# The loop order of the output matmuls in a fused attention, feed-forward and state-space kernel

## The chip, the cores and the metric

The kernel runs on one core of a Trainium2 chip. The metric is the device time of one execution in microseconds (us). The kernel before took 2099.67 us, the median of three runs (2097.25 to 2102.4).

## The reference, cut to what matters

One layer of 4 sequences of 256 rows, 512 columns, in four stages: causal attention with an adapter, a masked dense layer, a state-space mixer, the masked dense layer again. The change is in the mixer. With 128 heads of 64 columns and 8 groups of 16 heads:

```
proj = input_states @ in_proj_w.T              # gate, x, B, C, dt
xBC  = silu(depthwise_conv4(xBC) + conv_b)
cum  = cumsum(dt * A)                          # per head, within a chunk
scores = (C . B) * exp(cum_i - cum_j) * dt_j   # for j <= i
y    = scores @ x + inter-chunk part + D * x
g    = y * silu(gate);  g = g * rsqrt(mean(g*g) + eps) * norm_w
out  = g @ out_w.T
```

The kernel computes it without chunks: since the decay from row j to row i is exp(cum_i - cum_j) over the whole sequence, y of a head is one causal 256x256 matrix (C.B times decay) times x scaled by dt. Of that matrix the three 128x128 blocks that are not above the diagonal are held.

## The kernel before, in words

The mixer walks over 8 groups, and in each over 8 pairs of heads: 64 pairs. A pair's 2 heads of 64 columns fill the 128 partitions of one tile, with time along the free axis (4 sequences b, 1024 columns). For each pair TensorE (PE) does, in an order written out by hand in `body`:

- two products of a 128x512 weight tile with the normalized input (x and gate of the next pair), in three passes of high and low parts: 48 matmuls of 128x512 (L143 to L145);
- four blocks of the output projection (`out_rows`, again L143 to L145): 24 matmuls;
- spreading the running sums of two heads over all partitions (`spread_cum`, L1699);
- y of this pair: `y_of_pair` (L1742 to L1757), the function that changes;
- turning x of the next pair (`turn_x`, L1710).

VectorE (DVE) does three of the four convolution taps (L1518), the causal minimum (L1542), the product of decay and C.B (`mix`, L1551), the scaling by dt (L1527), the sums of the output (L1564), and adds D*x to y (L1640). ScalarE (ACT) does the exponentials and the silus, GpSimd (POOL) the splits into high and low parts and the gating. All waits are on semaphores set by hand.

In `y_of_pair`, `half` picks a PSUM bank (4 or 5), and each bank holds two sequences b. The name `a` is the head of the pair: head 0 writes PSUM partitions 0 to 63, head 1 partitions 64 to 127. The weight that is loaded is `x_dt`, 128 rows by 64 columns, so head 0 uses the left 64 columns of the array and head 1 the right 64; below they are called the left and the right half of the array. The data that streams through is `m`, the head's decay matrix. For each (a, b) there are two matmuls, both in f32: one of 256 columns (L1753), then one of 128 columns (L1755) that accumulates onto a part of it. In the trace each of these f32 matmuls stands as two loads of weights and two matmuls. Only the last matmul of a half tells DVE that the bank is ready (`y_done`).

Of the kernel before, what the change touches and what calls it, by code (L numbers as in the profile page):

```python
# [52 lines left out]
def at_least(engine, semaphore, value):  # L53

    if isinstance(value, int) and value <= 0:
        return
    engine.wait_ge(semaphore, value)
# [924 lines left out]
def build_mixer(nc, sh, ins):  # L982
    with ExitStack() as ctx:
# [271 lines left out]
        def blocks(ap):  # L1255

            return ap.rearrange("p (a c) -> p a c", c=P)
# [410 lines left out]
        def _(pe):  # L1668
# [73 lines left out]
            def y_of_pair(g, k, first):  # L1742
                pair = PAIRS * g + k

                at_least(pe, y_skip, 2 * pair)
                pe.wait_ge(mixed, GHEADS * g + 2 * k + 2)
                pe.wait_ge(aux_free, x_ready(g, k, first))
                for half in range(2):
                    for b in (2 * half, 2 * half + 1):
                        for a in range(2):  # L1750
                            out = ps[64 * a:64 * a + 64, 4 + half, (b % 2) * T:(b % 2 + 1) * T]
                            m = blocks(decay[:, a, b, :])
                            pe.matmul(out.rearrange("p (a c) -> p a c", c=P),  # L1753
                                      x_dt[:, 2 * b, 64 * a:64 * a + 64], m[:, 0::2, :], start=True, stop=False)
                            last = pe.matmul(out[:, P:T], x_dt[:, 2 * b + 1, 64 * a:64 * a + 64], m[:, 1, :],  # L1755
                                             start=False, stop=True)
                    last.then_inc(y_done, 1)  # L1757

            def x_ready(g, k, first):

                if k == 0:
                    return LEAD_AUX if first else n_aux(g, AUX[0])
                return n_aux(g, ("x", k - 1, 1)) + 1
# [13 lines left out]
            def body(g, first, last):  # L1777
                if not first:
                    before[0] = ("conv", n_conv(g - 1, CONVS[-1]))
                for k in range(PAIRS):  # L1780
                    has_next = not (last and k == PAIRS - 1)
                    if k == 0:
                        spread_cum(g, k, 0, first)
                        out_with(g, k, (0, 1), first)
                    if has_next:
                        next_product(g, ("x", k + 1))
                    if k == 0:
                        b_dot_c(g)
                    if k == 1 and not first:
                        sum_squares(g - 1, n_aux(g, ("var", 0)))  # L1790
                    if k:
                        out_with(g, k, (0,), first)
                    spread_cum(g, k, 1, first)
                    if k:
                        out_with(g, k, (1,), first)
                    if k == 0:
                        out_with(g, k, (2, 3), first)
                    if has_next:
                        next_product(g, ("g", k + 1))
                    if k:  # L1800
                        out_with(g, k, (2, 3), first)
                    y_of_pair(g, k, first)
                    if k < PAIRS - 1:
                        spread_cum(g, k + 1, 0, first)
                    if has_next and k < PAIRS - 1:
                        turn_x(n_aux(g, ("x", k, 0)), n_conv(g, ("x", k + 1)), (k + 1) % 2)
# [115 lines left out]
```

## Time and profile before

| | |
|---|---|
| median of three runs | 2099.67 us |
| the profiled execution, its own time | 2097.25 us |
| its span, first to last instruction | 2095.2 us |
| mean granted TensorE clock | 0.957 |
| PE busy | 1949.6 us (93%) |
| DVE busy | 1469.9 us (70%) |
| ACT busy | 1252.8 us (60%) |
| POOL busy | 1034.0 us (49%) |

The span is cut into groups of instructions by source line. PE is the engine of matmuls, PEld its loads of weights, which run beside the matmuls. A matmul's duration is longer than the distance to the next one's start, as they are pipelined; distances between starts are what a stream of matmuls costs.

### The profile page before, as it was taken

Reading aid. Unit: us, or ns where it says so; the run is one execution under the profiler, and the core shown is the slowest. Engines: PE = TensorE matmul, PEld = TensorE weight load, DVE = VectorE, ACT = ScalarE, POOL = GpSimd, SP = SyncE. Lnnn points to the kernel's source line nnn. Section 1 sums busy time; section 2 is a strip of 40 time slices with the busy share of each in tenths; the row PEclk is TensorE's granted clock in tenths of the full one; section 3 lists DMA queues with packets and bytes.
Section 4 is the critical chain, followed back from the end, with each engine's and each line's share of the span. In section 5 each row is a group of like instructions: output and inputs, shape, how many; then the busy total and the mean of one; then the engine's idle time right before and its main releaser. Section 6 shows DMA issues by size and latency. Waiting matters only on the chain. (4 is left out here: it accounts for less than half of the span.)

```text
span 2095.2 us, 32211 instructions
## 1 busy us (share of the span) xinstructions
PE 1949.6 (93%) x10956; PEld 1496.8 (71%) x10956; DVE 1469.9 (70%) x2060; ACT 1252.8 (60%) x2621; POOL 1034.0 (49%) x841
## 2 busy tenths in 40 slices
PE   6989997757999999999999999999999999999967
PEld 5855775546677777777777777777777777777755
DVE  5456545677777787677768777876877777678765
ACT  3221332325776777577767767775777577667733
POOL 4001000543566476556646664665566466646634
PEclk9965999869999999999999999999999999999988
DMA  3000000102111111111111111111111111111001
GB/s 101 1 1 21 2 1 3 33 21 68 41 36 29 45 31 41 40 35 36 38 37 38 37 30 42 36 41 34 41 36 31 43 32 41 33 41 36 21 5 67
DMA packets 40720, 70.50 MB, mean 34 GB/s; under 512 B 7392, under 2 KB 7520, under 8 KB 40544
## 3 DMA queue, kind: packets, MB, share of 16 engines
q1 hardware_dynamic: 39584, 68.21, 10.9%
q8 instruction: 97, 1.59, 0.3%
q14 instruction: 79, 0.65, 0.1%
q10 hardware_dynamic: 960, 0.05, 0.0%
HBM read 65.34 MB, written 2.88 MB: 33 GB/s over the span
## 5 line engine op out<-in xcount | busy, mean ns | idle before, releaser
L143 PE MATMUL ps<-mix_xnT_hi,mix_w_hi 128*128 128x512 f32 x1152 | 461.8, 401 | 12.0 <-DVE mix_bT L1518 7.0
L145 PE MATMUL ps<-mix_xnT_hi,mix_w_lo 128*128 128x512 f32 x1152 | 455.2, 395 | 0.0
L144 PE MATMUL ps<-mix_xnT_lo,mix_w_hi 128*128 128x512 f32 x1152 | 454.9, 395 | 0.0
L1308 POOL TENSOR_TENSOR mix_w_hi<-mix_w_raw,mix_ones 128x512 fp32r<-128x512 f32 x141 | 177.8, 1261 | 470.9 <-PE ps L145 468.0
L1518 DVE SCALAR_TENSOR_TENSOR mix_xT<-ps,mix_cur,mix_xT 128x510 f32<-128x510 f32 x378 | 280.7, 746 | 108.5 <-ACT mix_xT L1384 99.5
L1412 ACT ACTIVATE mix_decay<-mix_decay,mix_cur_ncum 128x128 f32<-128x128 f32 x1024 | 352.3, 396 | 0.0
L143 PEld LDWEIGHTS ps<-mix_xnT_hi,mix_w_hi 128*128 128x128 f32 x1152 | 217.4, 189 | 63.9 <-issue 12.8
L1551 DVE TENSOR_TENSOR mix_decay<-mix_decay,mix_cb 128x1536 f32<-128x1536 f32 x128 | 242.3, 1899 | 21.4 <-ACT mix_decay L1412 20.9
L145 PEld LDWEIGHTS ps<-mix_xnT_hi,mix_w_lo 128*128 128x128 f32 x1152 | 217.3, 189 | 51.0
L1407 ACT ACTIVATE mix_decay<-ps,mix_cur_ncum 128x128 f32<-128x128 f32 x512 | 183.1, 358 | 117.2 <-DVE mix_decay L1542 117.2
L144 PEld LDWEIGHTS ps<-mix_xnT_lo,mix_w_hi 128*128 128x128 f32 x1152 | 217.6, 189 | 47.7
L1333 POOL TENSOR_TENSOR mix_gated<-mix_xT,mix_gated 128x512 f32<-128x512 f32 x128 | 163.8, 1280 | 135.8 <-DVE mix_xT L1640 133.3
L143 PE MATMUL ps<-mix_wo_hi,mix_g_hi 128*128 128x512 f32 x512 | 211.4, 413 | 13.2 <-DVE mix_cb L1556 8.6
L1434 ACT ACTIVATE mix_g_hi<-mix_gated 128x512 fp32r<-128x512 f32 x128 | 81.0, 633 | 222.8 <-POOL mix_gated L1333 222.8
L145 PE MATMUL ps<-mix_wo_hi,mix_g_lo 128*128 128x512 f32 x512 | 203.5, 397 | 0.0
L144 PE MATMUL ps<-mix_wo_lo,mix_g_hi 128*128 128x512 f32 x512 | 203.2, 397 | 0.0
L1310 POOL TENSOR_TENSOR mix_w_lo<-mix_w_raw,mix_w_hi 128x512 fp32r<-128x512 f32 x141 | 181.2, 1285 | 11.1
L1564 DVE TENSOR_TENSOR mix_u<-mix_u,ps 128x512 f32<-128x512 f32 x192 | 126.7, 683 | 76.1 <-PE ps L145 76.0
L1753 PE MATMUL ps<-mix_decay,mix_x_dt 128*64 128x256 f32 x1024 | 168.4, 391 | 5.9 <-issue 5.6
L1338 POOL TENSOR_TENSOR mix_g_lo<-mix_gated,mix_g_hi 128x512 fp32r<-128x512 f32 x128 | 169.5, 1346 | 0.0
L1542 DVE TENSOR_TENSOR mix_decay<-ps,mask_kq 128x512 f32<-128x512 f32 x256 | 163.9, 682 | 5.1 <-PE ps L1699 3.7
L1640 DVE SCALAR_TENSOR_TENSOR mix_xT<-mix_xT,mix_cur,ps 128x512 f32<-128x512 f32 x128 | 95.7, 748 | 97.5 <-PE ps L1755 97.5
(271 smaller groups left out, 3488.2 us busy)
## 6 DMA issues: line engine op xcount, KB each, us to landing
mix_w_raw<-in_w_in_stream SPq DMA_DIRECT2D x144, 256.0 KB, 2.7
mix_wo_raw<-in_w_out_T SPq DMA_DIRECT2D x64, 256.0 KB, 2.9
att_w_raw<-in_w_attn_T SPq DMA_DIRECT2D x12, 256.0 KB, 2.7
x<-in_x SPq DMA_DIRECT2D x8, 256.0 KB, 4.5
ffn_w_raw<-in_w_ffn_T SPq DMA_DIRECT2D x2, 1024.0 KB, 6.3
out_rows<-x SPq DMA_DIRECT2D x8, 256.0 KB, 2.0
att_wp_raw<-in_w_proj_T SPq DMA_DIRECT2D x4, 256.0 KB, 2.7
cum_parts<-mdt_parts SPq DMA_DIRECT2D x3, 256.0 KB, 2.0
```

What stands on the lines that cost most here:

```text
L143: pe.matmul(out, lh, rh, start=(k == 0), stop=False)
L144: pe.matmul(out, lh, rl, start=False, stop=False)
L145: last = pe.matmul(out, ll, rh, start=False, stop=(k == tiles - 1))
L1308: pool.tensor_tensor(w_hi[:, at % 2, :, :], raw, one, ALU.mult).then_inc(w_hi_done, 1)
L1310: pool.tensor_tensor(w_lo[:, at % 2, :, :], raw, w_hi[:, at % 2, :, :].bitcast(F32), ALU.subtract).then_inc(w_lo_done, 1)
L1338: pool.tensor_tensor(g_lo[:, k % 4, cols], gated[:, k % 2, cols], g_hi[:, k % 4, cols].bitcast(F32), ALU.subtract).then_inc(g_lo_done, 1)
L1407: last = act.activation(decay[:, a, b, 2 * P:BLK], ps[:, 2 + b // 2, (b % 2) * T + P:(b % 2 + 1) * T], ACT.Exp, bias=cur_ncum[:, 2 * b, hc ...
L1412: last = act.activation(diag, diag, ACT.Exp, bias=cur_ncum[:, 2 * b + i, hc:hc + 1])
L1518: dve.scalar_tensor_tensor(out=d[:, :, shift:T], in0=src[:, :, 0:T - shift], scalar=w[:, MK - 1 - shift:MK - shift], in1=d[:, :, shift:T], ...
L1542: last = dve.tensor_tensor(decay[:, a, 2 * half:2 * half + 2, 0:T].rearrange("p b (i c) -> p b i c", c=P), ps[:, 2 + half, :].rearrange("p ...
L1551: dve.tensor_tensor(decay[:, a, :, :], decay[:, a, :, :], cb[:, :, :], ALU.mult).then_inc(mixed, 1)
L1753: pe.matmul(out.rearrange("p (a c) -> p a c", c=P), x_dt[:, 2 * b, 64 * a:64 * a + 64], m[:, 0::2, :], start=True, stop=False)
```

## The change

The loops over `b` and `a` within a half trade places. Every matmul, every operand, every wait and every signal stays.

```diff
                 for half in range(2):
-                    for b in (2 * half, 2 * half + 1):
-                        for a in range(2):
+                    for a in range(2):
+                        for b in (2 * half, 2 * half + 1):
                             out = ps[64 * a:64 * a + 64, 4 + half, (b % 2) * T:(b % 2 + 1) * T]
                             m = blocks(decay[:, a, b, :])
                             pe.matmul(out.rearrange("p (a c) -> p a c", c=P),
```

On PE, at the first half of any pair, the program of before and of the change has these eight rows, a row for each matmul; `ps` is PSUM, `mix_decay` the streamed matrix, `mix_x_dt` the weights, and the last column the shape of the output:

```order
L1753 MATMUL ps<-mix_decay,mix_x_dt 64x256
L1755 MATMUL ps<-mix_decay,mix_x_dt 64x128
L1753 MATMUL ps<-mix_decay,mix_x_dt 64x256
L1755 MATMUL ps<-mix_decay,mix_x_dt 64x128
L1753 MATMUL ps<-mix_decay,mix_x_dt 64x256
L1755 MATMUL ps<-mix_decay,mix_x_dt 64x128
L1753 MATMUL ps<-mix_decay,mix_x_dt 64x256
L1755 MATMUL ps<-mix_decay,mix_x_dt 64x128
```

The rows read the same in both kernels, as they name no partitions. What moved is the half of the array that each pair of rows uses: before, left, right, left, right; now, left, left, right, right (and the same again for the second half of the pair). On the other engines nothing moves.

## Rows read from the trace of the kernel before

**Rows 1.** The page: the span, busy time and share of each engine.
```profile
span 2095.2 us, 32211 instructions
PE 1949.6 (93%) x10956; PEld 1496.8 (71%) x10956; DVE 1469.9 (70%) x2060; ACT 1252.8 (60%) x2621; POOL 1034.0 (49%) x841
```

**Rows 2.** Stretches from one pair's first output matmul to the next pair's.
```profile
core 0: us, PE busy (x) PEld busy (x) DVE busy (x) ACT busy (x) POOL busy (x), PEclk, DMA share, GB/s
987.71:1009.53 21.82, 21.82 (x117) 16.81 (x116) 16.07 (x20) 16.52 (x38) 13.68 (x11) 1.00 0.12 37
1009.53:1031.36 21.83, 21.83 (x117) 16.81 (x116) 16.15 (x20) 16.53 (x38) 13.68 (x11) 1.00 0.13 37
```

**Rows 3.** PE's waits between 557 and 2010 us: total, times, longest.
```profile
engine line waited for: us in total, times, longest us
PE ps L143 <- DVE mix_cb L1556: 8.6, 7, 1.2
PE ps L1699 <- issue: 5.9, 5, 1.3
PE ps L1699 <- ACT mix_decay L1412: 1.9, 1, 1.9
PE ps L143 <- DVE mix_x_dt L1527: 1.2, 1, 1.2
```

**Rows 4.** Lines L1753 and L1755: duration in ns min/median/max.
```profile
L1753 PE MATMUL ps<-mix_decay,mix_x_dt x1024: 379/379/634, 514.7 to 2015.8; 128*64 128x256 f32 x171
L1755 PE MATMUL ps<-mix_decay,mix_x_dt x1024: 272/273/421, 515.2 to 2016.1; 128*64 128x128 f32 x171
```

**Rows 5.** PE's timeline at one pair: start, length, instruction, count.
```profile
1009.21 0.40 PE L145 MATMUL ps<-mix_wo_hi,mix_g_lo 128*128 128x512 f32 x1
1009.53 0.66 PE L1753 MATMUL ps<-mix_decay,mix_x_dt 128*64 128x256 f32 x4
1010.02 0.40 PE L1755 MATMUL ps<-mix_decay,mix_x_dt 128*64 128x128 f32 x4
1010.24 0.65 PE L1753 MATMUL ps<-mix_decay,mix_x_dt 128*64 128x256 f32 x4
1010.67 0.44 PE L1755 MATMUL ps<-mix_decay,mix_x_dt 128*64 128x128 f32 x4
1010.89 0.65 PE L1753 MATMUL ps<-mix_decay,mix_x_dt 128*64 128x256 f32 x4
1011.97 0.44 PE L1755 MATMUL ps<-mix_decay,mix_x_dt 128*64 128x128 f32 x4
1012.34 0.60 PE L1699 MATMUL ps<-mix_cum,mix_sel 48*128 48x512 bf16 x2
```

**Rows 6.** Weight loads that touch 1009.53 to 1009.538, then 1009.53 to 1009.56.
```profile
1009.53 0.13 PEld L1753 LDWEIGHTS ps<-mix_decay,mix_x_dt 128*64 128x64 f32 x1 [0.37 <-issue]
...
1009.53 0.15 PEld L1753 LDWEIGHTS ps<-mix_decay,mix_x_dt 128*64 128x64 f32 x2 [0.37 <-issue]
```

**Rows 7.** Weight loads touching 1010.136 to 1010.23, 1010.23 to 1010.2385, 1010.2385 to 1010.25.
```profile
1010.13 0.14 PEld L1753 LDWEIGHTS ps<-mix_decay,mix_x_dt 128*64 128x64 f32 x1
...
1010.13 0.25 PEld L1753 LDWEIGHTS ps<-mix_decay,mix_x_dt 128*64 128x64 f32 x2
...
1010.13 0.25 PEld L1753 LDWEIGHTS ps<-mix_decay,mix_x_dt 128*64 128x64 f32 x3
```

**Rows 8.** PE touching 1010.23 to 1010.2385.
```profile
1010.24 0.38 PE L1753 MATMUL ps<-mix_decay,mix_x_dt 128*64 128x256 f32 x1
```

**Rows 9.** Attention's four-tile matmuls: weight loads until 300.01, 300.02, 300.05.
```profile
300.00 0.11 PEld L682 LDWEIGHTS ps<-att_probs,att_v 128*32 128x32 f32 x1 [0.35 <-issue]
...
300.00 0.12 PEld L682 LDWEIGHTS ps<-att_probs,att_v 128*32 128x32 f32 x2 [0.35 <-issue]
...
300.00 0.15 PEld L682 LDWEIGHTS ps<-att_probs,att_v 128*32 128x32 f32 x6 [0.35 <-issue]
```

**Rows 10.** Attention's four-tile matmuls: PE's timeline.
```profile
300.00 0.66 PE L682 MATMUL ps<-att_probs,att_v 128*32 128x256 f32 x8
300.46 0.42 PE L683 MATMUL ps<-att_probs,att_v 128*32 128x128 f32 x8
```

**Rows 11.** DVE's timeline around the same pair.
```profile
1005.61 1.76 DVE L1551 TENSOR_TENSOR mix_decay<-mix_decay,mix_cb 128x1536 f32<-128x1536 f32 x1 [0.16 <-ACT mix_decay L1412]
1011.14 0.75 DVE L1640 SCALAR_TENSOR_TENSOR mix_xT<-mix_xT,mix_cur,ps 128x512 f32<-128x512 f32 x1 [0.81 <-PE ps L1755]
1012.44 0.75 DVE L1640 SCALAR_TENSOR_TENSOR mix_xT<-mix_xT,mix_cur,ps 128x512 f32<-128x512 f32 x1 [0.55 <-PE ps L1755]
```

## The prediction, made before the changed kernel ran

> **What bounds the kernel now.** I read the page first. PE is busy for 93% of the span, and the next engine, DVE, for 70% [rows 1]. A share over a whole span says little about the one place that changes, so next come the stretches from one pair's first output matmul to the next pair's. They take 21.82 and 21.83 us, PE is busy for all of it, and DVE, ACT and POOL for 16.1, 16.5 and 13.7 us [rows 2]. The waits say the same from the other side: between 557 and 2010 us, nearly the whole stretch in which pairs are worked on (514.7 to 2016.1, [rows 4]), PE waits for 17.6 us in total, in 14 waits [rows 3], and in the two periods of rows 2 not at all. So in the mixer each nanosecond that PE gains or loses is gained or lost by the kernel, and the question is only what the new loop order does to PE inside `y_of_pair`.
>
> Then the block itself [rows 5]. It starts at 1009.53 and the next instruction after it at 1012.34, so a pair's output costs PE 2.81 us. The reader should look at the counts. The program issues, for one sequence and one head, one L1753 and one L1755, which the trace shows as two matmuls each. In program order one would see two L1753, two L1755, two L1753, two L1755. The timeline shows four and four. The first matmuls of the right half of the array thus start before the left half's L1755, which stand ahead of them in the program. The starts say how much that is worth: from the second sequence on a sequence costs 0.65 us (1010.24 to 1010.89), 0.43 for four L1753 and 0.22 for four L1755. A 256-column matmul alone takes about 0.215 us of the array and a 128-column one 0.11, so one head of one sequence fills 2 x 0.215 + 2 x 0.11 = 0.65 us. Two heads in 0.65 us means that both halves of the array run at full rate side by side. This is the fact on which all depends: the block is at its floor, the change can't shorten it by much, and it keeps that only while PE finds work for the right half beside the left.
>
> **How far ahead does PE find it?** The change moves exactly this distance. Count entries as the trace does, a load and a matmul for each, so that a (head, sequence) is 8 entries. Before, the program alternates 8 left, 8 right. Now it is 16 left, 16 right, 16 left, 16 right. The first right entry stands 16 behind the first left one, not 8.
>
> Two places of the trace bound the reach. At the block's start the right half's first load, the 9th entry, comes well within 0.03 us of the left one [rows 6]: one load has started by 1009.538, two by 1009.56. Behind the left half's first load and matmul, its 6 other entries stood unstarted at that time. So at least 6 entries of one half can be held back while the other goes on. In attention four tiles of 32 columns have 8 entries each. All four have begun by 300.05, as six loads have [rows 9], and eight L682 stand ahead of eight L683 [rows 10]. There about 6 entries of each of three tiles, 18 in all, were passed. A single list of, say, 8 entries can't explain that; a short queue for each tile can.
>
> The upper bound comes from the next boundary. When the right half has started its last L1755 (the group at 1010.02 lasts 0.40 and one L1755 0.272, so the fourth began by 1010.15, [rows 4, 5]), its next load could come at once, as the left half's did at 1010.13. It doesn't: one load is all there is until 1010.23, and then the second (the left half's own next) and the third (the right half's) come within 0.02 us [rows 7]. What happened just then is that the left half's fifth matmul started, at 1010.24 [rows 8]. Ahead of the right load stood 7 unstarted entries of the left half until that matmul started, and 5 or 6 after it. At the block's start 6 were no obstacle; here 7 were. I take it that PE hands entries out in order into a queue for each tile, that a tile's queue holds 6 that haven't started, and that everything behind a full queue waits, whatever tile it is for. Before, this costs nothing, as the right half still has 0.10 us of work when it happens. Its limit shows nowhere in the time of before, and that is why the change can hit it.
>
> **The new block, step by step** (times from the left half's first matmul, by [rows 5]). The left half's run is 16 entries, and the right half's first can be handed out when at most 6 of them are unstarted, that is when 10 have started, the 10th being the fifth matmul. Before, the fifth left matmul starts at 1010.24 - 1009.53 = 0.71. So the right half begins at 0.71 and not at 0.01. A run of one half takes 0.71 for its first sequence and 0.65 for its second, 1.36. For the second half of the block the same holds the other way round: the left half's next run waits until the right half's fifth matmul has started, at 0.71 + 0.71 = 1.42. The left half ended its first run at 1.36, so it stands idle for 0.06 us, and its weights aren't loaded ahead. The right half's second run begins at 1.42 + 0.71 = 2.13 and ends at 2.13 + 1.36 = 3.49. Before, the block ends at 0.71 + 3 x 0.65 = 2.66, and some 0.05 later for the right half, 2.71. The difference is 0.78. As 0.71 comes from two rounded starts and enters four times, 0.74 to 0.78 is what the rows allow; I take 0.76 us for a pair.
>
> The kernel does this 64 times (1024 L1753, 16 a pair, [rows 4]): 64 x 0.76 = 48.6 us. Nothing hides it, since PE is full in the whole period [rows 2]. Nothing multiplies it either. The same semaphore is signalled at the end of each half: for the first bank about 0.65 us later than now, for the second 0.76. DVE's addition to y takes 0.75 [rows 11] and has the distance of a half, 1.42, to itself, as it had 1.30, so it doesn't pile up. What hangs on it (the next causal minimum, the exponentials) moves by the same 0.76 as PE's own next block and keeps its slack: the second `mix` ended at 1007.37 [rows 11], 2.16 us before the block began. The waits of rows 3 at the boundaries of groups lie behind y on both engines and shift with it. Edits elsewhere: none. DMA queues, loads and buffers are untouched, price zero.
>
> The sum by the profiled execution: 2097.25 + 48.6 = 2145.9. That execution lay 2.4 under the median of the three runs; by the median the sum is 2099.67 + 48.6 = 2148.3. I say 2147.
>
> The Trainium skill speaks to this in "TensorE: Matmul & The Clock Gate", Part 3, "The mechanism". It states that matmuls start and end strictly in program order, without reordering. By that rule the block of before would take four sequences one after the other with hardly any overlap, near 4 x 1.2 us, and the trace doesn't agree: it has 2.81 us, and four L1753 ahead of the L1755 [rows 5]. The same section gives PE a window of 64 entries in which it may look ahead. That rule speaks against my forecast, and it is the first rival.
>
> **Rivals.**
>
> *The reach is longer, no change.* The queue of a tile holds 14 or more, and the late load of [rows 7] has another reason, for example that a load for the right half may not pass a left one that is due. For it: nothing in the rows shows 14 refused, and at 1009.53 and 300.00 everything in sight was started at once [rows 6, 9]. Against it: the load comes with the left matmul's start to 0.01 us, and at the start of the block no such rule held it. Each half's own sequence is the same in both kernels, so with enough reach the block is the same and the time 2099.67. This is the case that isn't slower; it decides from 14 entries up, as then 16 are handed out while the first two start. The skill's window of 64 entries would hold the 32 of a half and give this time. Chance 0.12, and 0.02 more that the looser interleaving gains over 0.3% (in the 0.32 between the last projection matmul and the block, or in a conflict on the streamed reads that no row shows).
>
> *The reach lies between.* With a queue of 8 the right half starts when the fourth left matmul does, at about 0.60; with 12, at the second, 0.27. Twice that is less than 1.36, so the left half never stands idle and the lag is paid once: 64 x 0.27 = 17 to 64 x 0.6 = 38 us, 2117 to 2138. Chance 0.07.
>
> *No overlap at all.* If a full queue stops PE until it is empty, or the two halves run one after the other for a reason that the alternation hid, each half costs 2 x 1.36 = 2.72 and the block 5.44 and not 2.71: 64 x 2.73 = 175 us, 2275. The overlap at the end of each run speaks against it: in [rows 7] one start was enough to let the queue go on. Chance 0.05.
>
> *The clock falls.* With one half of the array idle at times PE might be granted less; it is 1.00 in both stretches of [rows 2]. The block is a seventh of the period, and PE is never without work in it. I give it no share of its own.
>
> **How the numbers follow.** The forecast, a lag of one half run and 0.74 to 0.78 a pair, has 0.74. Its own range is 2140 to 2156: 0.70 to 0.85 us a pair on a base of 2097 to 2102. The price of an operation that no row shows, a full queue, is bounded from below by 0 (the first rival; a gain is hardly possible as both halves are at full rate) and from above by 175 us. The range that I give reaches from the forecast down through the cases between, 2115 to 2156, which holds 0.8. Over 0.3% (6.3 us, about what a measurement of this kernel can tell from no change): faster 0.02, within 0.12, slower 0.86.
>
> **What would show it.** In the timeline of the changed kernel the distance from the first L1753 to the next L1699 is 3.57 and not 2.81 us, and the period of a pair 22.59. The block begins with two L1753, two L1755, and only then, 0.71 after the start, do loads and matmuls of two tiles come together; the last 0.65 us have one tile alone again. PE's waits stay as they are, and DVE's waits for L1755 grow by about the 0.76 a pair, which costs nothing. I'm wrong if the block still shows four and four from its first instant, or if its length differs from 3.57 by more than 0.1.

## The result, and the profile after

| | before | changed |
|---|---|---|
| median of 4 runs | 2100.54 us | 2146.49 us (2144.83 to 2150.49) |
| ratio | | 1.0221 (95% interval 1.0205 to 1.0235) |
| span of the profiled execution | 2095.2 us | 2145.0 us |
| period of a pair, middle of the mixer | 21.83 us | 22.59 us |
| block, first L1753 to the next L1699 | 2.81 us | 3.56 us |

The median of before is 2100.54 here, as a fourth run has joined the three known at the start. The kernel became 45.9 us slower. By the interval of the ratio that is 43 to 49 us; the spans differ by 49.8.

The page of the changed kernel. PE's and PEld's busy time grew by 48.8 and 36.3 us and POOL's by 2.5; DVE's and ACT's stayed, and so did every number of instructions; compare [rows 1].

```profile
span 2145.0 us, 32211 instructions
PE 1998.4 (93%) x10956; PEld 1533.1 (71%) x10956; DVE 1469.8 (69%) x2060; ACT 1252.7 (58%) x2621; POOL 1036.5 (48%) x841
```

The stretches from block to block, the answer to [rows 2]. PE is still busy for all of the period; DVE, ACT and POOL do the same work in 0.76 us more. The granted clock (PEclk) is 1.00 in both, as before.

```profile
core 0: us, PE busy (x) PEld busy (x) DVE busy (x) ACT busy (x) POOL busy (x), PEclk, DMA share, GB/s
1004.48:1027.07 22.59, 22.59 (x118) 17.40 (x117) 16.08 (x20) 16.53 (x38) 13.71 (x11) 1.00 0.12 36
1027.07:1049.65 22.58, 22.58 (x117) 17.38 (x116) 16.16 (x20) 16.52 (x38) 13.67 (x11) 1.00 0.12 36
```

PE's timeline through one block of the changed kernel (start, length, instruction, count), the answer to [rows 5].

```profile
1026.74 0.40 PE L145 MATMUL ps<-mix_wo_hi,mix_g_lo 128*128 128x512 f32 x1
1027.07 0.65 PE L1753 MATMUL ps<-mix_decay,mix_x_dt 128*64 128x256 f32 x2
1027.55 0.38 PE L1755 MATMUL ps<-mix_decay,mix_x_dt 128*64 128x128 f32 x2
1027.77 0.65 PE L1753 MATMUL ps<-mix_decay,mix_x_dt 128*64 128x256 f32 x4
1028.20 0.44 PE L1755 MATMUL ps<-mix_decay,mix_x_dt 128*64 128x128 f32 x4
1028.47 0.65 PE L1753 MATMUL ps<-mix_decay,mix_x_dt 128*64 128x256 f32 x4
1028.91 0.44 PE L1755 MATMUL ps<-mix_decay,mix_x_dt 128*64 128x128 f32 x4
1029.18 0.65 PE L1753 MATMUL ps<-mix_decay,mix_x_dt 128*64 128x256 f32 x4
1029.61 0.44 PE L1755 MATMUL ps<-mix_decay,mix_x_dt 128*64 128x128 f32 x4
1029.89 0.59 PE L1753 MATMUL ps<-mix_decay,mix_x_dt 128*64 128x256 f32 x2
1030.32 0.38 PE L1755 MATMUL ps<-mix_decay,mix_x_dt 128*64 128x128 f32 x2
1030.63 0.60 PE L1699 MATMUL ps<-mix_cum,mix_sel 48*128 48x512 bf16 x2
```

Read the counts. Before, every group had four. Two of them stand between the rows that [rows 5] show:

```profile
1011.32 0.44 PE L1755 MATMUL ps<-mix_decay,mix_x_dt 128*64 128x128 f32 x4
1011.54 0.65 PE L1753 MATMUL ps<-mix_decay,mix_x_dt 128*64 128x256 f32 x4
```

Now the first two groups and the last two have two: the left half of the array works alone for 0.70 us (1027.07 to 1027.77), and the right half alone at the end. In between, sequences start 0.70 or 0.71 apart (1027.77, 1028.47, 1029.18, 1029.89) and not 0.65. A half that has run dry waits for the other, and the load that opens its next run can't be hidden behind a matmul of its own: that is the 0.05 us.

### The profile page after: what moved, and what is told of

Its sections match the earlier page's. It is cut to its first block and busy times, and to the rows that moved or that the text cites. A ratio compares the mean times of both kernels' runs of the same rounds, so it can differ in the third digit from the quotient of the medians.

```text
span 2145.0 us, 32211 instructions
## 1 busy us (share of the span) xinstructions
PE 1998.4 (93%) x10956; PEld 1533.1 (71%) x10956; DVE 1469.8 (69%) x2060; ACT 1252.7 (58%) x2621; POOL 1036.5 (48%) x841
## 5 line engine op out<-in xcount | busy, mean ns | idle before, releaser
L145 PE MATMUL ps<-mix_xnT_hi,mix_w_lo 128*128 128x512 f32 x1152 | 455.1, 395 | 0.0
L144 PE MATMUL ps<-mix_xnT_lo,mix_w_hi 128*128 128x512 f32 x1152 | 454.9, 395 | 0.0
L145 PEld LDWEIGHTS ps<-mix_xnT_hi,mix_w_lo 128*128 128x128 f32 x1152 | 217.3, 189 | 50.9
L144 PEld LDWEIGHTS ps<-mix_xnT_lo,mix_w_hi 128*128 128x128 f32 x1152 | 217.6, 189 | 47.6
L1753 PE MATMUL ps<-mix_decay,mix_x_dt 128*64 128x256 f32 x1024 | 205.4, 393 | 5.7 <-issue 5.4
L144 PE MATMUL ps<-mix_wo_lo,mix_g_hi 128*128 128x512 f32 x512 | 203.5, 397 | 0.0
L145 PE MATMUL ps<-mix_wo_hi,mix_g_lo 128*128 128x512 f32 x512 | 203.1, 397 | 0.0
L1640 DVE SCALAR_TENSOR_TENSOR mix_xT<-mix_xT,mix_cur,ps 128x512 f32<-128x512 f32 x128 | 95.6, 747 | 146.1 <-PE ps L1755 146.1
```

Of the source, the lines that this page charges most:

```text
L144: pe.matmul(out, lh, rl, start=False, stop=False)
L145: last = pe.matmul(out, ll, rh, start=False, stop=(k == tiles - 1))
L1753: pe.matmul(out.rearrange("p (a c) -> p a c", c=P), x_dt[:, 2 * b, 64 * a:64 * a + 64], m[:, 0::2, :], start=True, stop=False)
```

## The experiments

In the runs below the kernel before had medians of 2097.43 us (first four) and 2098.72 us (last three). The first four expectations add to a before near 2100, so it is the differences that are to be compared there. All kernels differ from before, not from the change, and only as shown. "Block" is here the distance from the first to the last start of an output matmul, which stays within 0.003 us in at least 60 of the 64 pairs of each kernel: 2.60 before, 3.36 in the changed kernel. A small function `part(half, a, b, j)` issues L1753 (j = 0) or L1755 (j = 1) of before, so in the first four kernels the two lines have the numbers L1752 and L1754.

### Sides alternate after every matmul

```diff
-                    for b in (2 * half, 2 * half + 1):
-                        for a in range(2):
-                            ...
+                    for a, b, j in ((0, b0, 0), (1, b0, 0), (0, b0, 1), (1, b0, 1),
+                                    (0, b1, 0), (1, b1, 0), (0, b1, 1), (1, b1, 1)):
+                        last = part(half, a, b, j)
```

> The sides of the array alternate after every matmul: left L1753, right L1753, left L1755, right L1755. Runs of one side are 4 entries (2 loads, 2 matmuls), so nothing ever stands behind a full queue. Theory (6 unstarted entries per side, handed out in order): the right half's load at a sequence's start is no longer 0.10 us late, the right half trails the left by about 0.01 and not 0.06 us, first to last matmul start 2.56 us and not 2.60; 64 x 0.04 = about 3 us less than before, near 2098. Rival (the late load has another reason, such as a load that may not pass the other half's due load): it stays late, block and time as before, 2100.

Measured: 2093.28 us, ratio 0.9978 (0.9969 to 0.9987), block 2.55 us, period 21.77. This kernel is faster than the one before, by 4 us (2.7 to 6.5 by the interval). Its loads of weights at the boundary of the first and the second sequence, in a window that ends at 1012.32; the answer to [rows 7]:

```profile
1012.19 0.14 PEld L1754 LDWEIGHTS ps<-mix_decay,mix_x_dt 128*64 128x64 f32 x2
1012.29 0.14 PEld L1752 LDWEIGHTS ps<-mix_decay,mix_x_dt 128*64 128x64 f32 x2
```

Both halves' first loads of the second sequence are there together, 0.11 us before the matmuls at 1012.40; before, the right half's came only with the left half's matmul. The right half's first load passes the left half's second one, which stands ahead of it in the program. So no rule keeps a load behind the other half's, and a full queue explains why it was late before.

### Left, right, right, left

```diff
-                    for b in (2 * half, 2 * half + 1):
-                        for a in range(2):
-                            ...
+                    for a, b, j in ((0, b0, 0), (0, b0, 1), (1, b0, 0), (1, b0, 1),
+                                    (1, b1, 0), (1, b1, 1), (0, b1, 0), (0, b1, 1)):
+                        last = part(half, a, b, j)
```

> Order in each half: left, right for the first sequence, then right, left for the second, so runs of one side are 8, 16, 16, 16, 8 entries, with a long run that follows a short one. Theory: the right half starts at once (8 entries), later runs of 16 hold the other half back only a little since it has work of its own; first to last matmul start 2.7 to 2.75 us and not 2.60 or 3.36; 64 x 0.1 to 0.15 = 6 to 10 us over before, 2107 to 2110. Rival (a run of 16 costs a fixed wait wherever it stands, three of them here): three times 0.3 to 0.7 us, 2155 or more. Rival (reach of 14 or more, and the change's loss has another cause): 2100.

Measured: 2104.07 us, ratio 1.0033 (1.0022 to 1.0044), block 2.73 us. That is 6.6 us over before, where 6 to 10 were expected. The three runs of 16 entries cost 0.13 us together, while the change, also with 16-entry runs, loses 0.76. What makes a long run dear is that the other half has nothing to do meanwhile. Here the right half enters the long run at once, and each half has work queued when the other's run is handed out. PE's timeline shows four and four in all groups, with sequences 0.70 to 0.72 apart where a long run is passed:

```profile
1010.79 0.66 PE L1752 MATMUL ps<-mix_decay,mix_x_dt 128*64 128x256 f32 x4
1011.51 0.65 PE L1752 MATMUL ps<-mix_decay,mix_x_dt 128*64 128x256 f32 x4
1012.22 0.65 PE L1752 MATMUL ps<-mix_decay,mix_x_dt 128*64 128x256 f32 x4
1012.92 0.65 PE L1752 MATMUL ps<-mix_decay,mix_x_dt 128*64 128x256 f32 x4
```

### Runs of 12 entries

```diff
-                    for b in (2 * half, 2 * half + 1):
-                        for a in range(2):
-                            ...
+                    for a, b, j in ((0, b0, 0), (0, b0, 1), (0, b1, 0), (1, b0, 0),
+                                    (1, b0, 1), (1, b1, 0), (0, b1, 1), (1, b1, 1)):
+                        last = part(half, a, b, j)
```

> Runs of one side of 12, 12, 4, 4, 12, 12, 4, 4 entries. Theory: the right half's first load comes when 6 of the left half's entries have started, with its third matmul, 0.48 us after the start; first to last matmul start 3.03 us; 64 x 0.43 = 27 us over before, 2128. With a queue of 8 entries it would be 0.27 and 2.81 us, 2114. Rival (the right half is let go only when the left begins its second sequence): 0.70 us and about 3.2, 2140. Rival (the number of streamed columns that haven't started decides, not entries): 0.48 or 0.60 us.

Measured: 2126.74 us, ratio 1.0121 (1.0099 to 1.0143), block 3.03 us in all but two of the pairs. The timeline of PE:

```profile
1021.27 0.65 PE L1752 MATMUL ps<-mix_decay,mix_x_dt 128*64 128x256 f32 x2
1021.75 0.27 PE L1754 MATMUL ps<-mix_decay,mix_x_dt 128*64 128x128 f32 x1
1021.76 0.43 PE L1752 MATMUL ps<-mix_decay,mix_x_dt 128*64 128x256 f32 x1
1021.86 0.27 PE L1754 MATMUL ps<-mix_decay,mix_x_dt 128*64 128x128 f32 x1
```

The left half's third matmul (its first L1754) starts at 1021.75, and the right half's first L1752 at 1021.76, 0.49 us after the block began. 12 entries less 6 that have started (three loads, three matmuls) are 6. This is the sharpest of the runs: a queue of 5 gives the same instant here, but would have held back the 9th entry in [rows 6]; a queue of 7 or 8 gives 0.27; and the rival that ties the release to the second sequence gives 0.70.

### The whole left half first

```diff
-                for half in range(2):
-                    for b in (2 * half, 2 * half + 1):
-                        for a in range(2):
-                            ...
-                    last.then_inc(y_done, 1)
+                for a in range(2):
+                    for half in range(2):
+                        for b in (2 * half, 2 * half + 1):
+                            for j in range(2):
+                                last = part(half, a, b, j)
+                        if a:
+                            last.then_inc(y_done, 1)
```

> The whole left half of the block first (32 entries), then the whole right half; DVE is told of each bank when the right half has finished it, so it hears of the first later. Theory: the right half's first load comes with the left half's 13th matmul (26 entries started), 2.00 us after the start; it overlaps with the left for the last 0.65 us alone; first to last matmul start 4.55 us, 64 x 1.95 = 125 us over before, 2225. Rival (let go at the left half's second sequence, whatever the run's length): 0.70 and about 3.3 us, 2145. Rival (no overlap at all): 5.2 us, 2270.

Measured: 2221.43 us, ratio 1.0582 (1.0564 to 1.06), block 4.55 us. A run of 32 entries costs 1.95 us a pair over before. The timeline shows where the halves meet:

```profile
1049.20 0.65 PE L1752 MATMUL ps<-mix_decay,mix_x_dt 128*64 128x256 f32 x2
...
1050.55 0.59 PE L1752 MATMUL ps<-mix_decay,mix_x_dt 128*64 128x256 f32 x2
1050.99 0.38 PE L1754 MATMUL ps<-mix_decay,mix_x_dt 128*64 128x128 f32 x2
1051.20 0.65 PE L1752 MATMUL ps<-mix_decay,mix_x_dt 128*64 128x256 f32 x4
1051.64 0.44 PE L1754 MATMUL ps<-mix_decay,mix_x_dt 128*64 128x128 f32 x4
1051.91 0.59 PE L1752 MATMUL ps<-mix_decay,mix_x_dt 128*64 128x256 f32 x2
```

Three sequences of one half alone, then one group of four and four from 2.00 us on, then three sequences alone. The 13th matmul of the left half is the first of its fourth sequence, and it starts at 1051.20. This excludes a release at a fixed place or time. The later signals to DVE cost PE nothing: the period is 23.77 us, 1.94 over before, and the block has 1.95 of it.

### More entries for the same columns

```diff
-                            pe.matmul(out.rearrange("p (a c) -> p a c", c=P),
-                                      x_dt[:, 2 * b, 64 * a:64 * a + 64], m[:, 0::2, :], start=True, stop=False)
+                            w = x_dt[:, 2 * b, 64 * a:64 * a + 64]
+                            pe.matmul(out[:, 0:P], w, m[:, 0, :], start=True, stop=True, skip_group_check=True)
+                            pe.matmul(out[:, P:T], w, m[:, 2, :], start=True, stop=False, skip_group_check=True)
                             last = pe.matmul(out[:, P:T], x_dt[:, 2 * b + 1, 64 * a:64 * a + 64], m[:, 1, :],
-                                             start=False, stop=True)
+                                             start=False, stop=True, skip_group_check=True)
```

> The order of before, but each L1753 of 256 columns is split into two matmuls of 128 columns. A head and sequence streams the same columns and now has 12 entries and not 8. Theory (a queue of 6 entries): the right half's first load comes with the left half's third matmul, about 0.27 us after the start and not 0.01; first to last matmul start 2.84 us against 2.60; 64 x 0.24 = 15 us over before. Rival (what counts is the streamed columns that haven't started: up to 512 were let pass, 768 held back): the right half starts at once or with the second matmul, 0.16 us at most; block 2.60 to 2.7, 0 to 6 us. Rival (run length in time or sequences decides): 2.60, no change but for a small cost of more loads.

Measured: 2113.42 us, ratio 1.0077 (1.005 to 1.0103), block 2.84 us. The order of halves is that of before, and so are the columns. The loads of weights touching a window that ends at 1015.768, then one that ends at 1015.775 (L1754 is here the first of the three matmuls):

```profile
1015.50 0.19 PEld L1754 LDWEIGHTS ps<-mix_decay,mix_x_dt 128*64 128x64 f32 x2 [0.37 <-issue]
1015.66 0.14 PEld L1755 LDWEIGHTS ps<-mix_decay,mix_x_dt 128*64 128x64 f32 x1
...
1015.50 0.19 PEld L1754 LDWEIGHTS ps<-mix_decay,mix_x_dt 128*64 128x64 f32 x2 [0.37 <-issue]
1015.66 0.25 PEld L1755 LDWEIGHTS ps<-mix_decay,mix_x_dt 128*64 128x64 f32 x2
1015.77 0.13 PEld L1754 LDWEIGHTS ps<-mix_decay,mix_x_dt 128*64 128x64 f32 x1
```

The right half's first load is the one at 1015.77, 0.27 us after the start, with the left half's third matmul. Counting unstarted columns would have let it go by 0.16, when 512 are left. So entries are counted. (There are also more loads to do, but a half keeps its pace of 0.11 us a matmul: the left half's second and third sequence of six start at 1016.20 and 1016.86, 0.66 us apart.)

### The spreads with all 128 rows

```diff
-        sel = sb("sel", [3 * GHEADS, GHEADS, P], BF16)
+        sel = sb("sel", [P, GHEADS, P], BF16)
...
-        cum = sb("cum", [3 * GHEADS, ROWS], BF16)
+        cum = sb("cum", [P, ROWS], BF16)
...
+                if first:
+                    sp.wait_ge(cum_zeroed, 1)
...
+            pool.memset(cum[:, :], 0.0).then_inc(cum_zeroed, 1)
```

> The order of before in the outputs; the operands of the two spreads of the running sums (L1699) get 128 rows, rows 48 to 127 zero, where they had 48. Same columns, same result. Theory: in the trace of before a matmul that follows one with another shape of rows or columns starts 0.09 us late (0.32 and not 0.23 before a spread, 0.30 and not 0.22 behind it), because the array must empty first; 3 of the 5 changes of shape in a pair go, 0.09 to 0.12 each: 64 x 0.3 = 17 to 25 us less, 2073 to 2080. Rival (the gap belongs to the bf16 type or to the wait on a semaphore, not to the 48 rows): 2098.

Measured: 2074.65 us, ratio 0.9883 (0.9865 to 0.9901), period 21.41 us. The block of outputs is that of before (2.60); all the gain lies around the spreads. PE's timeline of this kernel, where L1702 is the spread:

```profile
1014.36 0.39 PE L145 MATMUL ps<-mix_wo_hi,mix_g_lo 128*128 128x512 f32 x1
1014.59 0.60 PE L1702 MATMUL ps<-mix_cum,mix_sel 128*128 128x512 bf16 x2
1014.84 0.58 PE L143 MATMUL ps<-mix_wo_hi,mix_g_hi 128*128 128x512 f32 x1
1015.26 0.39 PE L144 MATMUL ps<-mix_wo_lo,mix_g_hi 128*128 128x512 f32 x1
```

and the same place in the kernel before:

```profile
1020.55 0.39 PE L145 MATMUL ps<-mix_wo_hi,mix_g_lo 128*128 128x512 f32 x1
1020.87 0.60 PE L1699 MATMUL ps<-mix_cum,mix_sel 48*128 48x512 bf16 x2
1021.40 0.50 PE L143 MATMUL ps<-mix_wo_hi,mix_g_hi 128*128 128x512 f32 x1
1021.74 0.39 PE L144 MATMUL ps<-mix_wo_lo,mix_g_hi 128*128 128x512 f32 x1
```

From L145 to L144 it is 1.19 us before and 0.90 now. The spread starts 0.23 and not 0.32 behind L145, and the next matmul's load no longer waits for it. The pair's other spread is followed by `turn_x`, and from it to the next L144 it is 1.70 us before (the first row here, with 1012.34 of [rows 5]) and 1.56 now (the other two):

```profile
1014.04 0.39 PE L144 MATMUL ps<-mix_xnT_lo,mix_w_hi 128*128 128x512 f32 x1
...
1006.29 0.61 PE L1702 MATMUL ps<-mix_cum,mix_sel 128*128 128x512 bf16 x2
1007.85 0.39 PE L144 MATMUL ps<-mix_xnT_lo,mix_w_hi 128*128 128x512 f32 x1
```

The two places give 0.29 and 0.14 us, and the period fell by 0.42. The expectation's 0.09 to 0.12 a change of shape, 0.3 in all, was too small behind the spreads; the time it gave, 17 to 25 us less, still holds the 24.1 measured. The type and the waits stayed as they were, so the 48 rows are the cause. The columns are the same, and 80 rows of zeros are streamed for nothing; they cost less than the change of shape. This has nothing to do with the loop order: it was tried because the same timeline showed the gaps.

### Both

The first and the sixth edit together.

> Both: sides alternate after every matmul, and the spreads have 128 rows. Theory: the two gains add, 3 to 5 us of the alternation and that of the rows; 2069 to 2077. If the spreads' gaps aren't due to their rows it is the alternation's gain alone, 2093.

Measured: 2070.66 us, ratio 0.9868 (0.9851 to 0.9886), period 21.35 us, block 2.55. The gains add: 4.2 and 24.1 us apart, 28.1 together. This is the fastest of all the kernels, 3.5% below the changed one.

```profile
998.85:1020.20 21.35, 21.35 (x117) 16.60 (x116) 16.14 (x20) 16.51 (x38) 13.95 (x11) 1.00 0.14 38
```

## Why the prediction was right, point by point

**The bound.** Right. PE's work grew by 0.76 us a pair and the period by 0.76 (21.83 to 22.59). PE's waits in the mixer are the same to 0.1 us; the first rows of the changed kernel between 560 and 2060 us, the answer to [rows 3]:

```profile
PE ps L143 <- DVE mix_cb L1556: 8.6, 7, 1.2
PE ps L1699 <- issue: 5.8, 5, 1.3
PE ps L1699 <- ACT mix_decay L1412: 1.9, 1, 1.9
```

**The queue of 6 entries for a tile, handed out in order.** This was an inference from one late load. The runs agree with it from five sides. The first right entry stands 4, 8, 12, 16 and 32 behind the first left one, and begins 0.01, 0.01, 0.49, 0.70 and 2.00 us later, with the first, first, third, fifth and thirteenth matmul of the left half. With 4 and 8 nothing is held back (2 and 6 left entries haven't started then), and with 12, 16 and 32 the right half is let go each time that 6 are left. Twelve entries of shorter matmuls give the third matmul again, now at 0.27. No trace shows the queue itself; it is the one account among those weighed that gives all of these times.

**The lag and the idle half.** The prediction took 0.215 us for a 256-column matmul alone, which its rows show only with both halves at work. The run of 32 entries shows one half alone: 0.44 us for two L1752 (1050.55 to 1050.99) and 0.21 for two L1754 (to 1051.20), so 0.65 is right for a sequence. Predicted: starts at 0, 0.71, 1.42 and 2.13, block to next 3.57. Measured in the timeline: 0, 0.70, 1.40, 2.11 (for the second runs as the groups of 1028.47 and 1029.18 begin) and 3.56. The 0.71 was a rounded 0.70, as the text said it might be.

**The sum.** 64 x 0.76 = 48.6 us against 45.9 by the medians, 43 to 49 by the interval, and 49.8 by the spans. The time was said to be 2147 and is 2146.49; that it is this close is partly luck, as the median of before alone has moved between 2097.4 and 2100.5 in these studies.

**What hangs on it.** Predicted: DVE waits 0.76 us more a pair for L1755 and nothing comes of it. Its waits of this kind grew from 97.5 to 146.1 us, and 48.6 / 64 = 0.76. Its two additions to y in the changed kernel lie 1.41 apart and not 1.30 (compare [rows 11]) and don't meet:

```profile
1029.33 0.75 DVE L1640 SCALAR_TENSOR_TENSOR mix_xT<-mix_xT,mix_cur,ps 128x512 f32<-128x512 f32 x1 [1.46 <-PE ps L1755]
1030.74 0.75 DVE L1640 SCALAR_TENSOR_TENSOR mix_xT<-mix_xT,mix_cur,ps 128x512 f32<-128x512 f32 x1 [0.67 <-PE ps L1755]
```

**Where it missed.** Two statements about the kernel before were wrong. It said that the full queue "costs nothing" there, and that the block is at its floor. Alternating after every matmul takes 0.05 us off each block and 4.2 us off the kernel. The prediction gave the right half 0.10 us of work when the queue fills. That is so, but the load comes only 0.10 later, when that work has all but run out, and so most of it isn't hidden. This happens once in a block, at the end of the first sequence. The groups of four L1755 show it: the first lasts 0.40 us, with the right half 0.01 behind, and all later ones 0.44 ([rows 5] and 1011.32 above), with the right half 0.06 behind; in the kernel that alternates all four last 0.39. At the later boundaries that lag of 0.06 us is what hides the load. The prediction's own sum had it as "some 0.05": the term was seen and taken as given, not as a cost. A small slip besides: 0.70 us a pair on 2097 gives 2142 for the low end of its own range, not 2140.

**The rivals.** A longer reach would have left the time at 2100. No overlap at all would have cost 175 us; even with 32 entries in a row the loss is 124 us, and 0.65 us overlap. The cases between, of a queue of 8 or 12, are excluded by the run with 12 entries. The clock didn't fall: it is 1.00 in the stretches of both kernels, and its mean is 0.957 in both profiled executions.

The Trainium skill, "TensorE: Matmul & The Clock Gate", Part 3, "The mechanism", has both rules that were weighed: matmuls start and end strictly in program order, and a window of 64 entries out of which PE takes loads of weights early, if they go to another group of rows or to the background buffer. The first doesn't agree with these runs: matmuls of the right half start before earlier ones of the left half in every kernel here. (The prediction's "near 4 x 1.2 us" for it is without working; each half has to start two L1753 and a first L1755 before the other may begin, 0.43 + 0.11, which makes about 4 x 1.08.) The second can't be carried over as the prediction did, since both halves of the array use all 128 rows and matmuls pass each other too; a run of 16 entries already held the right half's first load back for 0.70 us.

**What stays open.** Whether the hand-out is built as a queue for each tile or as something else with the same limit. Whether the 6 are six places for anything or three for loads and three for matmuls: in this kernel loads and matmuls always alternate. And whether the number is the same for the tiles of 32 columns in attention, where [rows 9] show only that about 6 fit.

## What to carry to other kernels

When matmuls use different parts of the array, issue them in the finest alternation that the data allows: the parts run side by side only as far as a short queue for each reaches, and a longer run on one side holds up all that stands behind it, at the price of the work that the other side could have done meanwhile. The sign to look for is in the counts of the timeline: groups that merge across both tiles (four and four) against groups of two. Where PE is full, also look at the gaps around matmuls whose operands have fewer rows than their neighbours; padding them with zeros saved 24 us of 2099 here. Against runs of 8 entries the finest alternation gained only 4.2 us here; runs that outgrow the queue cost up to 124.

## What the runs showed of the hardware that was not expected

- The reach across the halves of the array was forecast at 6 entries, but not that it would be so exact. In the four kernels with the long runs (12, 16 and 32 entries, and 12 with shorter matmuls) the right half's first matmul starts 5 to 7 ns behind the left half's third, fifth, thirteenth and third, in each of the 64 pairs. The block lengths of the first five experiments, worked out from that one number before they ran, were 2.56, 2.7 to 2.75, 3.03, 4.55 and 2.84 us; measured were 2.55, 2.73, 3.03, 4.55 and 2.84.
- A change of shape between neighbours costs more than its gap. Three of the five changes of shape in a pair went with the padding and saved 0.42 us a pair (21.83 to 21.41): 0.09 where the one spread between projections begins, 0.20 behind it and 0.14 behind the other, where the next load of weights had waited. In the Trainium skill, "TensorEngine Tiling (Array Packing)", "Key Properties", says that a change of tiling mode drains the engine; this trace agrees, with a spread that starts 0.32 us behind its neighbour with 48 rows and 0.23 with 128.
